# Attention on one core: each pair's values multiplied one pair later, ahead of the scores

**Profile.** The page is one execution under the profiler, slowest core; times in us unless marked ns, Lnnn a source line. Parts: engine busy times, 40 slices in busy tenths (PEclk is TensorE's granted clock), DMA queues, the critical chain, the costliest instruction groups (busy, mean ns, idle before and its releaser), DMA issues.

```text
span 398.7 us, 7396 instructions
## 1 busy us (share of the span) xinstructions
PE 361.0 (91%) x2567; PEld 304.5 (76%) x2567; DVE 238.9 (60%) x691; ACT 172.9 (43%) x463; POOL 147.7 (37%) x130
## 2 busy tenths in 40 slices
PE   0996896989999999999889998999999999999994
PEld 0654575867877787788568776899999999999994
DVE  1700466998487568757857879923375566665520
ACT  1145135677668757866753451101332232232231
POOL 6777201234356124200003025620545446446224
PEclk9998899899999999999999999999999999999999
DMA  7980000000445300000000001256446376373122
GB/s 194 337 318 5 2 1 2 1 2 2 122 172 200 137 0 0 0 2 1 0 2 2 1 13 67 93 153 229 165 108 222 84 245 206 90 255 77 15 20 25
DMA packets 14828, 35.57 MB, mean 89 GB/s; under 512 B 3728, under 2 KB 10368, under 8 KB 13520
## 3 DMA queue, kind: packets, MB, share of 16 engines
q1 hardware_dynamic: 8656, 24.73, 18.5%
q0 software_dynamic: 6144, 10.48, 10.6%
HBM read 27.48 MB, written 7.75 MB: 88 GB/s over the span
## 4 chain that ended last, share of the span: by engine, by line
PE 64%; DVE 14%; POOL 9%; issue 6%; ACT 5%; DMA 1%; DVEq 0%; ACTq 0%; POOLq 0%
PE bank L520 8%; POOL g L385 8%; PE bank L524 5%; PE bank L523 5%; PE bank L521 5%; PE bank L522 5%; PE bank L720 5%; PE bank L1002 4%; PE bank L692 4%; PE bank L704 4%; PE bank L915 4%; PE bank L805 4%; DVE wins L1617 2%; DVE negmax L1388 1%; PE bank L973 1%
## 5 line engine op out<-in xcount | busy, mean ns | idle before, releaser
L1200 ACT ACTIVATE gate<-bank 128x320 f32<-128x320 f32 (+1 forms) x60 | 28.1, 470 | 69.4 <-PE bank L524 69.3
L485 POOL DMA_INDIRECT out_tokens<-ye,wn x24 | 39.1, 1631 | 34.8 <-ACT ye L1235 21.2
L1520 DVE TENSOR_TENSOR he<-gate,bank 128x320 f32<-128x320 f32 x48 | 23.4, 488 | 45.5 <-PE bank L524 45.5
L1119 ACT ACTIVATE prob<-bank,negmax 128x256 f32<-128x256 f32 x96 | 44.5, 472 | 7.2 <-DVE negmax L1388 7.2
L1388 DVE TENSOR_REDUCE negmax<-bank 128x2 f32<-128x512 f32 x48 | 32.9, 686 | 11.3 <-PE bank L692 11.1
L1002 PE MATMUL bank<-w2e,he 128*128 128x192 f32 x192 | 34.8, 333 | 1.0 <-DVE ye L1655 1.0
L385 POOL DMA_INDIRECT g<-in_x,idx_s x32 | 31.2, 975 | 10.4 <-issue 9.4
L1002 PEld LDWEIGHTS bank<-w2e,he 128*128 128x128 f32 x192 | 30.8, 190 | 3.6 <-issue 2.6
L704 PE MATMUL bank<-ident,prob 128*128 128x128 f32 x192 | 29.8, 278 | 3.1 <-ACT prob_t L1128 3.0
L495 POOL TENSOR_SCALAR we<-raw 128x3072 fp32r<-128x3072 f32 x6 | 16.5, 2752 | 43.5 <-PE bank L524 38.6
L1396 DVE TENSOR_SCALAR prob<-prob,rinv 128x256 f32<-128x256 f32 x96 | 30.7, 362 | 1.7
(11 more groups left out here) (236 smaller groups left out, 892.9 us busy)
## 6 DMA issues: line engine op xcount, KB each, us to landing
raw<-in_w SPq DMA_DIRECT2D x8, 1536.0 KB, 7.1
w2e<-in_w SPq DMA_DIRECT2D x6, 576.0 KB, 6.8
slots_in<-empty POOLq DMA_DIRECT2D x4, 645.0 KB, 3.6
xd<-slots_in SPq DMA_DIRECT2D x8, 258.0 KB, 6.8
raw<-in_w POOLq DMA_DIRECT2D x4, 384.0 KB, 3.5
w2e<-in_wqkv SPq DMA_DIRECT2D x1, 1152.0 KB, 7.6
wq_rest<-in_wqkv SPq DMA_DIRECT2D x1, 1152.0 KB, 9.9
w2e<-in_w POOLq DMA_DIRECT2D x2, 576.0 KB, 5.5
```

Of the source, the lines that this page charges most:

```text
L485: nc.gpsimd.indirect_dma_start(out=out, out_offset=bass.IndirectOffsetOnAxis(ap=wn[0:rows, par, s, 1:2].bitcast(I32), axis=0), in_=ye[0:ro ...
L1119: last = fn(prob[:, at, half], bank[:, at, half * TOK:(half + 1) * TOK], ACT.Exp, bias=negmax[:, at, half:half + 1], accum_out=rowsum[:, a ...
```

**Starting point.**

| | before |
|---|---|
| median of runs | 400.47 us |
| profiled execution | 400.77 us |
| its span | 398.7 us |
| PE busy | 361.0 us (91%) |
| DVE busy | 238.9 us (60%) |
| ACT busy | 172.9 us (43%) |
| PE idle before the turn (L704), ended by ACT | 3.0 us |
| PE idle before a projection (L520), ended by DVE | 4.6 us |

**Task.**

```python
# h: [4 images, 256 tokens, 192], from a patch tokenizer
qkv = layernorm(h) @ W_qkv.T                 # 12 heads of 64
logits = einsum('bhtd,bhsd->bhts', q, k) * 8
att = softmax(logits, axis=-1)
o = einsum('bhts,bhsd->bhtd', att, v)
h = h + concat(o) @ W_out.T
h = h + moe(layernorm(h))                    # 8 experts, top 2, and a shared one
```

**Change tried.** At an even head PE now multiplies the values of a pair one pair later, ahead of that head's scores, and not behind its turn. In the first three images the last two pairs' values come together at the image's end; in the last image the fifth pair keeps its place. ACT copies the outputs correspondingly later, and the buffer of turned probabilities holds six heads, not four.

```diff
+TURNED = 6
-        prob_t = sb("prob_t", [P, 4, 2, TOK], F32, early)
+        prob_t = sb("prob_t", [P, TURNED, 2, TOK], F32, early)
...
-                        t = mm(bank[side * DH:(side + 1) * DH, 5, 0:TOK], v[:, sh, hd * DH:(hd + 1) * DH], prob_t[:, hd % 4, sh],
+                        t = mm(bank[side * DH:(side + 1) * DH, 5, 0:TOK], v[:, sh, hd * DH:(hd + 1) * DH], prob_t[:, hd % TURNED, sh],
...
                 for hd in range(HEADS):
+                    if hd > 2 and hd % 2 == 0:
+                        values(b, hd // 2 - 2)
                     if hd and hd % 2 == 0 and hd < HEADS - 2:
                         scores(b, hd // 2 + 1)
...
-                    if hd and hd % 2 == 0:
-                        values(b, hd // 2 - 1)
+                    if hd == HEADS - 2 and last:
+                        values(b, PAIRS - 2)
...
                     scores(b + 1, 1)
+                    values(b, PAIRS - 2)
                     values(b, PAIRS - 1)
                     turn_probs(b + 1, 0)
...
-                if hd >= 4:
-                    sc.wait_ge(pv_done, u - 2 - hd % 2)
-                fn(prob_t[:, hd % 4].rearrange("p s t -> p (s t)"), bank[:, 3, :], ACT.Copy).then_inc(pt_ready, 1)
+                if hd >= TURNED:
+                    sc.wait_ge(pv_done, u - TURNED + 2 - hd % 2)
+                fn(prob_t[:, hd % TURNED].rearrange("p s t -> p (s t)"), bank[:, 3, :], ACT.Copy).then_inc(pt_ready, 1)
...
-                    if hd >= 2 and hd % 2 == 0:
-                        copy_o(b, hd // 2 - 1)
+                    if hd >= 4 and hd % 2 == 0:
+                        copy_o(b, hd // 2 - 2)
+                    if hd == HEADS - 2 and last:
+                        copy_o(b, PAIRS - 2)
...
                     copy_k(b + 1, AHEAD - 1)
+                if not last:
+                    copy_o(b, PAIRS - 2)
                 copy_o(b, PAIRS - 1)
```

**Outcome.** New time over old: 1.038, so slower.

The kernel after the change takes 415.14 us (median of 4 runs, 414.29 to 417.06) against 400.11 us before (median of 4 runs, one more than in the table of the kernel before); the ratio is 1.038 with a 95% interval of 1.0332 to 1.0427. It is 15.0 us slower, twice the 7 us that were forecast, and lies above the range of 402.5 to 412 us.

What follows compares the result with a forecast made beforehand. PE was taken to bound attention, with 1.2 us idle per image. Waits of 2.5 us in each of three images and 0.7 plus 1.5 us in the last, near 9.5 us, were cut to plus 7: 407.5 us, range 402.5 to 412.

Steps and rivals of the forecast that it cites:

- the direction, and the bound: Attention stage: PE bounds it and the change removes no PE work; 0.82 chance slower, 0.07 faster.
- four of the waits: Middle image: new PE waits of 0.7, 0.7, 0.4 and 0.7 us, 2.5 us in all.
- the projections at heads 3 and 9: After the turns of heads 2 and 8: nothing covers DVE's work before the next projection, 0.7 us each.
- the turn of head 7: The wait moves here from head 6's turn, costing 0.4 us more than the 0.68 us saved.
- the second values at the image's end: At an image's end they wait until ACT has copied bank 5, about 0.7 us more.
- head 4, with a projection of v behind its turn: Heads 4 and 10: a projection of v stands in the emptied place, so nothing is lost there.
- slack elsewhere may return a third of it: Whole kernel: the summed waits, near 9.5 us, were reduced to plus 7 us.
- the last image, 2.2 us forecast: Last image: 0.7 us, plus 1.5 us because no projections stand behind head 6.
- two pairs that have no projections to fill the wait for their softmax: Last image behind head 6: each pair's scores-to-scores loop lengthens by up to 1.08 us; 1.5 us counted.

**Why the prediction was wrong.**

**The cause of the 15 us.** TensorE (PE) runs its program in order and was busy for 34.4 of the 35.5 us of an image. The values, the products of turned softmax and v, take it 1.08 us a pair; they stood behind the turn (the transposition of the softmax) of each even head, where they filled the time in which ScalarE and VectorE emptied the banks that PE had just written. The change took them out of that place, and PE waits there instead. With values a pair late but behind the turn again the kernel took 408.07 us, so the place ahead of the scores costs 7.1 us of the 15.0. With the first pair also back at head 2 it took 404.7 us: a gap at head 2 costs 3.4 us more than one at head 4, where a projection of v covers part of it. With the fifth pair's values between the last turn and the last projection of an image, and not directly ahead of the sixth pair's, it took 400.87 us: the end of the image costs 3.8 us. The runs of the kernel at 408.07 us spread from 407.08 to 410.57, so the first two shares are known to some 2 us.

In that last kernel the second to fourth pairs' values come a pair late and the fifth's, in three images, a head late, and it takes 0.7 us more than the kernel before (400.87 against 400.22, the interval reaching to 1.5 us). For these pairs coming late is not the cost; where the values stand is. For the first and the fifth pair the step back filled a place and ended most of the lateness at once, so there the releasers of the waits decide: at head 3 it was VectorE's reading of the projection's bank, at the image's end ScalarE's copy of the first of two outputs. The larger buffer alone gave 399.76 us and costs nothing.

**Right: the direction, and the bound.** The forecast was slower, because PE bounds attention and the change removes none of its work. PE's busy time in a middle image indeed moved by 0.3 us only; the other 3.4 of the 3.7 us by which the image grew are waiting.

**Right: four of the waits.** The forecast named four places in a middle image where PE would now wait. Forecast against measured: the projections at heads 3 and 9, with only a turn left ahead of them, 0.7 each against 0.63 and 0.60 us; the turn of head 7, 0.4 us more than the 0.68 us saved at head 6, against 0.55 us more (1.23); the second values at the image's end, 0.7 against 0.60 us. They sum to 2.4 us where 2.5 had been said. The Trainium skill, "Perfetto Trace Analysis", section "Matmuls", advises rotating independent matmul groups through different PSUM banks, so that emptying one overlaps with the next group. The trace agrees for the image's end: two pairs' values in one bank, back to back, cost PE 0.60 us an image until ScalarE had copied the first out.

**Wrong: the list of waits was taken for complete.** It was said that head 4, with a projection of v behind its turn, loses nothing. The projection at head 5 lost nothing, but the turn of the next image's x (the same transposition, of the next image's normalized input) behind it did: it waits for ScalarE's copy of v, which stands in ScalarE's order behind two exponentials and the copy of the turned head, and that cost 0.54 us. Two knock-on waits were not counted either (0.18 us at the turn of head 3, 0.17 us more at the last projection), nor the 0.32 us that PE's busy time grows. Together these are 1.2 us in a middle image: 3.7 measured against 2.5.

**Wrong: "slack elsewhere may return a third of it".** The forecast added its waits to near 9.5 us (its terms make 9.7) and took them down to 7 us by this. No row showed such slack; an engine that is busy for 97% of an image has 1.2 us of it. Nothing was returned: the first image grew by 2.1 us, the middle ones by 3.7 us each, the last by 4.2 us, 13.7 of the 14.0 us by which the span grew. The difference between forecast and profile is made up so: 7 us forecast, 2.7 taken off without a reason, 2.4 missed in the two middle images, 0.4 too much for the first image and 2.0 missed in the last give 13.7 us, as the two profiled executions differ (414.50 against 400.77). The medians differ by 1.3 us more.

**Wrong: the last image, 2.2 us forecast, 4.2 us measured.** The forecast put 0.7 us at head 3, and 1.5 us for two pairs that have no projections to fill the wait for their softmax. In the profiled execution the image holds 0.68 us at head 3 and a wait of 1.82 us before the turn of head 7, where the turns of heads 6 and 8 had waited 0.62 and 0.34 us before, so 0.86 us and not 1.5. Two things had not been counted: 1.05 us before the fifth pair's values for the bank that the fourth still held, and about 1.6 us of low clock: with the granted clock at 0.50 the values took 1.98 us for 1.08, and the two turns after them 0.46 and 0.22 us more. With the last image alone put back to the old order the kernel took 410.9 us, 4.2 us less than with the whole change, so these belong to that image's order. How much of them the low clock has in a typical execution stays open, as a low clock also appeared with the old order there.

**A reason that fell on the way.** After the result it seemed that the values were missed between the scores and the maximum that VectorE takes of them. With the values straight behind the scores the kernel still took 409.19 us, and a middle image only 0.57 us less: behind the scores they still stand ahead of the even head's projection and delay it too. In a middle image the chain that needs cover begins at that projection: in the changed kernel, at head 8, it ended at 170.12 us, ScalarE and VectorE had read its bank by 171.10, and the 0.6 us turn was all that PE had in between. The reason held in the last image alone, where no projections stand behind head 6: it took 29.43 us in that order against 32.79, some 1.6 us of it by the clock.

**What to carry to other kernels.**

On an in-order engine that bounds a stage, a block of work has a second use: the time it gives other engines to empty what was written just ahead of it. Before moving one, list every wait that its place covers, down to the next consumer of each bank and copy, and fill the place again or choose one that other work already covers. Do not discount a sum of new waits by slack that no row shows; and look at the stretch's ends, where moved blocks meet in one bank.

**What the runs showed of the hardware.**

The granted clock fell to 0.50, the lower of TensorE's two levels (1.2 and 2.4 GHz), for about 3 us late in the last image (211.1 to 214.2 us), after PE had been busy for only 0.17 us between 208 and 210. With the old order in that image, and waits of the same length as in the kernel before, one execution had the low clock there (0.94 over the image) and the kernel before had not (1.00). A thin stretch of work directly ahead is not needed for it: with the old order everywhere and only the larger buffer, the granted clock was 1.00 from 208 to 212 us and 0.53 from 212 to 216 us, while PE was busy throughout from 204 us on; the kernel before had 1.00 in the same stretch. The Trainium skill, "TensorE: Matmul & The Clock Gate", section "Part 1: The HAM clock gate", says of the warming up that the point at which the clock changes varies from run to run of one kernel. The traces agree for a stretch that the change does not touch: from 40 to 50 us, with 34 matmul instructions in each, the granted clock was 0.86 in the kernel before, 0.81 in the kernel after and 0.94 with the last image in the old order. No run here settles what decides the point of the fall.
